# The second convolution's loads issued by ScalarE on its own queue, eight chunks ahead

### What does this kernel compute?

```python
x = x + conv3x3(group_norm(x), kernels mixed per image by a softmax routing) + bias   # reflect padding
x = x + L1(group_norm(x))

# L1: one scale for the whole batch, values quantised to integers
scale_input = jnp.max(jnp.abs(x_cl)) / 2.0 ** 7
x_q = jnp.round(jnp.clip(x_cl / scale_input, -127, 127))
acc = conv3x3(x_q, weight_int8)                      # zero padding
out = acc * (scale_input * scale_weight) + bias
```

### What was edited?

The semaphores of loads and stores in the second stage become rings of eight. The sync engine issues stores only, each as soon as its chunk is done. ScalarE, before it scales chunk n, also waits for the store of chunk n - 8, and after the activation issues the load of chunk n + 8 on its own queue. Its loops are unrolled over the 16 chunks of an image.

```diff
-                def step1(b, j, u, loads):
-                    n = b * KC + j * RING + u
-                    sp.wait_ge(out_done, 2 * n + (2 + AHEAD))
-                    sp.dma_start(out[b, j * RING + u], xs[:, j * RING + u, 0:CW]).then_inc(out_sent[u], 16)
-                    if loads:
-
-                        place = (u + 1) % RING
-                        sp.wait_ge(out_sent[place], 16 * (b * (KC // RING) + j + (u + 1) // RING))
-                        k = j * RING + u + AHEAD1
-                        sp.dma_start(xs[:, k % KC if isinstance(k, int) else k, 0:CW],
-                                     mid_chunks[b * KC + j * RING + (u + AHEAD1)]).then_inc(mid_in[(u + AHEAD1) % RING], 16)
...
+                with sp.Fori(0, B) as b:
+                    with sp.Fori(0, KC // RING1) as j:
+                        for u in range(RING1):
+                            sp.wait_ge(out_done, 2 * (b * KC + j * RING1 + u) + (2 + AHEAD))
+                            sp.dma_start(out[b, j * RING1 + u], xs[:, j * RING1 + u, 0:CW]).then_inc(out_sent[u], 16)
...
-                def scaled(b, j, u, first_image):
-                    n = b * KC + j * RING + u
+                def scaled(b, k, first_image, loads):
+                    n = b * KC + k
+                    u, j = k % RING1, k // RING1
                     if not first_image:
-                        act.wait_ge(mid_in[u], 16 * (b * (KC // RING) + j + (1 - KC // RING)))
+                        act.wait_ge(mid_in[u], 16 * (b * (KC // RING1) + j + (1 - KC // RING1)))
 
                     act.wait_ge(q16_done, n + (AHEAD - 1))
-                    nc.scalar.activation(y[:, u % 2, :], xs[:, j * RING + u, 0:CW], ACT.Identity,
+                    if loads:
+
+                        act.wait_ge(out_sent[u], 16 * (b * (KC // RING1) + j))
+                    act.sem_inc(load_turn, 1)
+                    nc.scalar.activation(y[:, k % 2, :], xs[:, k, 0:CW], ACT.Identity,
                                          scale=q_scale[:, bass.ds(b, 1)], bias=q_bias[:, bass.ds(b, 1)]).then_inc(scaled_done, 1)
+                    if loads:
+                        act.dma_start(xs[:, (k + RING1) % KC, 0:CW], mid_chunks[b * KC + (k + RING1)]).then_inc(mid_in[u], 16)
...
-                with act.Fori(0, KC // RING) as j:
-                    for u in range(RING):
-                        scaled(0, j, u, True)
-                with act.Fori(1, B) as b:
-                    with act.Fori(0, KC // RING) as j:
-                        for u in range(RING):
-                            scaled(b, j, u, False)
+                for k in range(KC):
+                    scaled(0, k, True, k >= RING1)
+                with act.Fori(1, B - 1) as b:
+                    for k in range(KC):
+                        scaled(b, k, False, True)
+                for k in range(KC):
+                    scaled(B - 1, k, False, k < RING1)
```

More of the change, by code:

```diff
@@ L30 @@
 AHEAD = 4
-AHEAD1 = 7
+RING1 = 8
 EPS = 1e-5
@@ L205, in conv_preact_pair @@
         quant_ready = sem("quant_ready")
-        mid_in = sems("mid_in", RING)
-        out_sent = sems("out_sent", RING)
+        mid_in = sems("mid_in", RING1)
+        out_sent = sems("out_sent", RING1)
         scaled_done = sem("scaled_done")
@@ L318, in _ @@
                     sp.wait_ge(mid_out[e], SENT[e] * (N // 2 + 1))
-                def step1(b, j, u, loads):
-                    n = b * KC + j * RING + u
-                    sp.wait_ge(out_done, 2 * n + (2 + AHEAD))
-                    sp.dma_start(out[b, j * RING + u], xs[:, j * RING + u, 0:CW]).then_inc(out_sent[u], 16)
-                    if loads:
-                        place = (u + 1) % RING
-                        sp.wait_ge(out_sent[place], 16 * (b * (KC // RING) + j + (u + 1) // RING))
-                        k = j * RING + u + AHEAD1
-                        sp.dma_start(xs[:, k % KC if isinstance(k, int) else k, 0:CW],
-                                     mid_chunks[b * KC + j * RING + (u + AHEAD1)]).then_inc(mid_in[(u + AHEAD1) % RING], 16)
-                def image1(b, first_image, last_image):
-                    with sp.Fori(0, KC // RING - 2) as j:
-                        for u in range(RING):
-                            step1(b, j, u, not first_image)
-                    for j in range(KC // RING - 2, KC // RING):
-                        for u in range(RING):
[L338 to L347, removed]
+                with sp.Fori(0, B) as b:
[3 more added lines that the diff above has]
+                            sp.dma_start(out[b, j * RING1 + u], xs[:, j * RING1 + u, 0:CW]).then_inc(out_sent[u], 16)
+                for u in range(RING1):
+                    sp.wait_ge(out_sent[u], 16 * (N // RING1))
             @block.gpsimd
```

### What did one profiled run look like?

One profiled execution on the slowest core, in us unless ns is written; L12 is line 12 of the kernel. 1 busy time (PEld: TensorE's weight loads), 2 busy tenths in 40 slices (PEclk: granted clock), 3 DMA queues, 4 the chain that ended last, 5 costly groups with the idle time before them and its releaser, 6 DMA issues.

```text
span 3181.5 us, 111718 instructions
## 1 busy us (share of the span) xinstructions
PE 2737.9 (86%) x46278; PEld 1088.7 (34%) x46406; DVE 2611.7 (82%) x2855; ACT 1580.5 (50%) x1057; POOL 1198.6 (38%) x950
## 2 busy tenths in 40 slices
PE   2999999999999999999999688888888888888887
PEld 0333433343334333433343233332222322233222
DVE  7778877877787788778874599998888888888887
ACT  0665665566556655665666544443333333333332
POOL 2776676666676676676667200000000000000000
PEclk9999999999999999999999899999999999999999
DMA  7988998898889988998899579999999999999998
GB/s 288 331 309 297 331 327 300 299 332 322 299 302 336 317 300 302 345 314 298 301 327 308 178 323 423 426 414 387 382 377 385 381 382 384 383 384 384 382 386 329
DMA packets 194154, 1079.70 MB, mean 339 GB/s; under 512 B 29280, under 2 KB 29280, under 8 KB 95744
## 3 DMA queue, kind: packets, MB, share of 16 engines
q1 hardware_dynamic: 194048, 1078.73, 91.8%
HBM read 541.74 MB, written 536.87 MB: 339 GB/s over the span
## 4 chain that ended last, share of the span: by engine, by line
PE 38%; DMA 22%; DVE 15%; issue 13%; ACT 4%; POOL 4%; SPq 3%; DVEq 1%; ACTq 0%; POOLq 0%
PE acc L567 17%; DMA xs<-mid 17%; PE acc L549 13%; PE acc L671 5%; DVE xs L934 4%; DVE y L919 4%; DVE bn L714 3%; DMA mid<-y 3%; ACT y L515 3%; DMA xs<-in_x 2%; POOL stage L399 2%; PE acc L686 2%; DVE maxs L806 2%; ACT y L479 1%; PE acc L676 1%
## 5 line engine op out<-in xcount | busy, mean ns | idle before, releaser
L515 ACT ACTIVATE y<-xs,q_bias,q_scale 128x2048 f32 x256 | 536.1, 2094 | 838.5 <-DMA xs<-mid 719.6
L567 PE MATMUL acc<-stage,w 32*32 32x512 f32 x23808 | 871.1, 598 | 63.7 <-PE acc L567 61.0
L671 PE MATMUL acc<-stage,w 128*128 128x512 bf16 x2944 | 731.3, 400 | 178.3 <-DVE xs L934 166.4
L403 POOL TENSOR_TENSOR stage<-xs,cst 128x2056 f32<-128x2056 f32 x224 | 804.6, 3612 | 56.7 <-PE acc L567 55.1
L806 DVE TENSOR_REDUCE maxs<-squared 128x2048 f32 (+1 forms) x256 | 582.7, 2276 | 266.3 <-ACT squared L484 266.3
L549 PE MATMUL acc<-stage,w 64*32 64x512 f32 x12288 | 713.8, 601 | 53.5 <-issue 32.7
L479 ACT ACTIVATE y<-acc,y_bias 128x2048 f32<-128x2048 f32 x256 | 503.4, 1967 | 469.5 <-DMA mid<-y 203.5
L934 DVE SCALAR_TENSOR_TENSOR xs<-acc,out_scale,xs 128x1024 f32 (+1 forms) x512 | 642.5, 1279 | 65.5 <-PE acc L686 62.6
L714 DVE BATCH_NORM_STATS2 bn<-xs 128x6 f32<-128x512 f32 x1024 | 625.7, 679 | 59.6 <-DMA xs<-in_x 52.0
L484 ACT ACTIVATE squared<-y,minus_mean 128x2048 f32<-128x2048 f32 x256 | 512.7, 2003 | 189.4 <-DVE maxs L806 172.3
L567 PEld LDWEIGHTS acc<-stage,w 32*32 32x32 f32 x23808 | 392.3, 103 | 528.2 <-issue 462.2
(11 more groups left out here) (100 smaller groups left out, 560.9 us busy)
## 6 DMA issues: line engine op xcount, KB each, us to landing
xs<-in_x SPq DMA_DIRECT2D x256, 1028.0 KB, 9.1
xs<-mid SPq DMA_DIRECT2D x256, 1024.0 KB, 14.2
out<-xs SPq DMA_DIRECT2D x256, 1024.0 KB, 12.3
mid<-y SPq DMA_DIRECT2D x256, 512.0 KB, 7.5
mid<-y SPq DMA_DIRECT2D x256, 256.0 KB
mid<-y SPq DMA_DIRECT2D x512, 128.0 KB
edges<-in_ends SPq DMA_DIRECT2D x16, 128.5 KB, 6.2
squared<-in_w_int SPq DMA_DIRECT2D x1, 864.0 KB, 4.7
```

Source lines behind the costliest of these rows:

```text
L403: copied = nc.gpsimd.tensor_tensor(stage[:, c % PLACES, :], xs[:, slot_of(c, odd), :], one.to_broadcast([P, G * WP]), ALU.mult)
L515: nc.scalar.activation(y[:, u % 2, :], xs[:, j * RING + u, 0:CW], ACT.Identity, scale=q_scale[:, bass.ds(b, 1)], bias=q_bias[:, bass.ds(b, ...
L567: made = nc.tensor.matmul(acc[quadrant(2 - 2 * (q // 2) + (h ^ t % 2)), at:at + W], w32[quadrant(r), (3 + dx) * T:(4 + dx) * T], rows[:, d ...
L671: nc.tensor.matmul(acc[:, at(a)], w8[:, tap:tap + P], far(a)[:, dx:dx + W], start=(dx == 0), stop=(dx == 2))
```

### How long did it take before?

| | us |
|---|---|
| time, median of 3 (lowest, highest) | 3191.23 (3188.92, 3193.71) |
| the profiled execution | 3183.28 |
| its span | 3181.5 |
| busy: PE, DVE, ACT, POOL | 2737.9, 2611.7, 1580.5, 1198.6 |

### What did the forecast say?

The prediction took the DMA engines' rate, busy for 0.99 at 382 GB/s, as the main limit after 2130 us. A deeper queue would save only 19 us: 3191 less 19 gives 3172 us, range 3100 to 3207 us.

### What happened to the run time?

The kernel now needs 3.0% less time.

The changed kernel takes 3094.59 us (three runs, 3092.63 to 3094.62), against 3191.23 us before: a ratio of 0.9695, 95% interval 0.9673 to 0.9717. That is 96.6 us less; the forecast of 3172 us, with a range down to 3100, missed it.

The account below looks back on a forecast made before the run.

Parts of the forecast that it names:

- the case of the larger gain: Second convolution after 2130 us: depth is the limit, eight chunks of lead restore 4.92 us per chunk; 104 us less, 3087 us.
- The step that failed: Second convolution after 2130 us: DMA engine rate, not depth, is the main limit; a deeper queue saves 10 to 20 us.
- The other reading of the prediction: Second convolution: loads issued eight chunks ahead, about 40 us, not three, return the loop to VectorE's 4.92 us; 3087 us.
- The strongest way to a slower end: Two queues alternate packets, 426 GB/s falls to 382, 270 us up to 2130 become 301; 3222 us; slower overall 0.28.
- the issues of 0.35 us: ScalarE in the second convolution, with 76 of 200 us of work, easily takes 0.35 us of load issue per chunk.
- The wait for the store eight chunks back: Second convolution: this wait has about three chunks, 15 us, against a store's 12.4 us.

### Why was the prediction wrong?

The direction was right and so was the case of the larger gain, which was worked out at 3087 us and then put aside; 3172 us was taken in its place, 77 us too high. (By its own figures, 4.92 in place of 5.49 us per chunk over 1,050 us, that case gives 109 us and 3082 us, not 104 and 3087.)

The step that failed was this: from a DMA share of 0.99, and from 4.9 transfers in flight at 382 GB/s against 4.0 at 426, it took the rate of the DMA engines themselves as the limit after 2130 us, so that a deeper queue could win back only the 1 to 2 per cent of time in which engines stood empty. Most packets were no slower. Four of five 8 KB packets (81%) took 309 ns in the slow stretch too; the mean rose from 310 to 337 ns through few long ones, 8.2% of them over 400 ns, against 0.2% from 2000 to 2100 us. A transfer is 2.46 us of such work for an engine and came every 2.74 us, which would be a share of 0.90; the share read 0.99, since the long packets count as busy throughout. So 0.99 was no proof of a limit. The many transfers in flight were those of one engine of 16 that had fallen 7.8 us behind the rest, not a full queue in all.

The main cause of the 96.6 us is that loads and stores no longer share one queue with the store ahead of the load. With the load on the sync engine's queue, behind the store, issued 3.5 us after the start of a scaling, the kernel took 3200.7 us; with the same lead and moment and only the load moved to ScalarE's queue it took 3103.9 us. At about the old moment the same move took it from 3183.5 to 3100.2 us. Three chunks of lead on two queues gave 3093.6 us, the same as the change's eight. Staying on one queue and only swapping the two issues, load before store, took it from 3183.5 to 3105.6 us; this also sends the load 0.5 us earlier. What both remove is a stall of about 1 us at the start of a load in the one DMA engine that lags. Before, 29 of its 73 loads between 2400 and 2800 us had it; with the load first none of 79 had it, and on two queues its loads land 4.95 to 5.19 us apart without exception, which leaves no room for one. It went from 2.74 to 2.51 us per transfer, which is 383 and 418 GB/s. As every transfer lands with its slowest engine, that was the pace of the kernel.

The other reading of the prediction, that the depth of eight chunks brings the loop back to VectorE's pace, had nearly the right time for a reason that the runs refute. With twelve chunks ahead on one queue the kernel took 3157.3 us: 426 GB/s for longer, until the lag had grown to 20 us, and then 356 GB/s. There the load went out 0.6 us ahead of the next store and the stalls came all the same, so on one queue the order helps at a lag of 8 us and did not at 20 us. Nor did the loop come back to VectorE's 4.92 us per chunk; it runs at 5.03, two transfers of the lagging engine.

The strongest way to a slower end was that two queues alternate packet by packet and pull the good stretch down to 382 GB/s. That did not happen: from 1980 to 2020 us the changed kernel moved 426 GB/s, as before. The two queues did interleave: in the changed kernel the lagging engine ends a load and a store 1.25 and 3.75 us apart by turns, and 0.2 and 4.8 us apart where load and store are issued at one time, though a transfer alone takes it 2.5 us. With this the pace was kept; that the interleaving as such prevents the stall is not shown. The Trainium skill says the same of the mechanism (page "DMA: Bandwidth & Descriptors", section "Queues, rings and completion order": each engine goes round the queues that have work, packet by packet), and the landings agree with it. The section "Issuing engines are not separate DMA queues" of that page says that starting transfers from several engines saves only the time to issue them. Here the measurement differs and decides: 3200.7 against 3103.9 us with the loads on ScalarE's queue at the same moment, while the issue takes 0.35 us on either.

Of the smaller points one was right: ScalarE took the issues of 0.35 us with no loss that shows. The wait for the store eight chunks back was expected to be over in time, with 15 us for a store of 12.4 us. In the changed kernel a store takes 18.8 us and this wait is what ScalarE stands at, 532.5 us in all. It did not slow the loop below the lagging engine's pace: with the load on its own queue but issued three chunks ahead, ScalarE waited for loads instead, and the time was the same.

What stays open: why the lagging engine stalls when it begins a load while the 15 others are in the middle of one. That it happens there is counted for the kernel before, 58 of 67 such loads against 0 of 79 others between 2200 and 3000 us; contention for the reads of `mid` would fit, but no run shows it. The theory that led to the swap of load and store on one queue had the other engines at a store at that time, and the count says at a load: that the swap would help was right for a wrong reason. And on one queue the order of the two issues was not parted from the earlier moment of the load.

### What carries over to other kernels?

A DMA share of 0.99 does not say that the DMA engines are at their limit: compare GB/s with the best stretch of the same loop, and ask the packets' times before taking the lower rate as the ceiling. Where a loop loads and stores steadily at close to full rate, try the loads and the stores on different queues, or, where there is one queue, the load ahead of the store; here each was worth 78 to 97 us of 3.2 ms. A longer lead alone only put the fall off. And where latencies creep up at a steady rate, look for the one engine that falls behind, since every transfer lands with it.

### What did the runs show of the hardware?

One of the 16 DMA engines fell behind in all eleven kernels. Without stalls it needed 2.50 to 2.53 us per 1 MB transfer, against 2.46 us, 2 to 3% more, which shows only after the loop has run long enough: its lag grew by 2 to 3 us in 100 us. The Trainium skill (page "DMA: Bandwidth & Descriptors", section "Latency and other measured facts") names two engines that are usually slower, and ties that, as a best guess, to transfers that GpSimd issues; here the sync engine and ScalarE issued them all and one engine lagged all the same, and the trace does not tell its number. The stalls at the start of a load, 1.1 us on average before and 1.8 us with twelve chunks of lead, were not expected either, nor that the order of two issues in one queue, 0.54 us apart, moves a kernel of 3.1 ms by 2.4%.
